# Grouping the part-array products in the order of a two-layer kernel on one core

## The chip, the cores and the metric

The kernel runs on one core of a Trainium2 chip. The metric is the device time of one execution in microseconds (us). TensorE is called PE here, VectorE DVE, ScalarE ACT, GpSimd POOL, SyncE SP.

## What is computed

Eight images of 256 channels by 64 x 64 go through two layers, all in f32.

- Layer 0: a group norm, q, k and v by one product with `w_qkv`, and local attention: each position attends with four heads to a 3 x 3 neighbourhood, softmax over the nine logits, a weighted sum of the values, an output projection, a residual.
- Layer 1: a group norm and a modulated deformable 3 x 3 convolution. A plain 3 x 3 conv gives 27 numbers for each position (18 offsets, 9 masks); for each of nine taps the four corners around the shifted position are gathered, blended by bilinear weights times the mask, and contracted with the weight; again a residual.

```
om  = conv3x3(x, w_off)                      # 18 offsets, 9 masks
v   = sum over 4 corners of x[corner] * weight * sigmoid(mask)
out = einsum('bckhw,ock->bohw', v, w)        # 9 taps, 256 x 256
```

## The kernel before

An image is worked on in eight chunks of 512 positions (8 rows of 64). `order_of_steps` writes one list of steps for all images, and every engine walks through the same list and does its part of each step, with semaphores between them. So the list is the order of every queue: SP's (L679), POOL's (L760), PE's (L789), ACT's (L1020) and DVE's (L1173).

**The main loop** is the deformable conv of image b: 144 pairs (two blocks of 128 gathered positions for one tap). For each pair the list holds `lerp` (DVE blends the four corners, L1436 and L1443), `turn` of the pair before (PE: the conv products of an earlier pair at L803, then four transposes of the blend at L1010; ACT evacuates them at L1169), the gather for a later pair (POOL, L784) and `scale` of the pair after next (ACT at L1158, or DVE at L1423 while the offset stage runs). In the text "a pair" on PE is L803 and L1010 together, and T with a number is a pair's turn.

**The fill** puts steps of the next image's `front` between these, twice in a pair: it takes steps until a budget, which grows with the pair, is used up. Each kind of step has a weight; empty steps (`hop`, `IDLE`) count too. The last image's conv has no front beside it, and the front of the first image runs alone at the start.

**A front** is layer 0 and then the offset stage. In layer 0 of a chunk:

- `xn` normalises the input (ACT, L1071), `qkv` makes q, k (PE, L841) and v (L844).
- `s` makes scores for one parity of key rows and one pair of heads: small products of 64 rows of the array (PE, L865; L869 zeroes what lies outside), and DVE multiplies them with a band (L1189) into buffer E. There are four such steps in a chunk, two for each parity.
- `ext` sums them to logits (PE, L880), ACT writes them to LS (L1028), `lt` transposes (PE, L890); softmax on DVE and ACT.
- `sel`, the placings, spread the attention weights over the key blocks (PE, L914, 32 rows of the array; DVE L1189), and `pv` multiplies them with the values (PE, L933, 64 columns of the array), one step for each pair of heads; ACT evacuates to ACX (L1028).
- `proj` is the projection (PE, L946). DVE adds the residual (L1227 adds that of layer 1).

The offset stage of a chunk: `pd` fills a padded normalised copy KP (ACT, L1122), `tp` transposes it for the gather table (PE, L962), `om` makes the 27 channels in three steps of 8, 8 and 2 products (PE, L977 and L984, 32 columns of the array at a time), `om.out` evacuates and writes the table (ACT, L1143; SP), `ot` transposes the offsets (PE, L994), and `w.pos` to `w.mix` make indices and weights (DVE, L1363 to L1411). Behind that stage stand the first scores of the image after.

Streams of steps are interleaved by `alternate` (L76), one step of each stream in turn. PSUM has six banks for this work (`NBANK`) and E six buffers; V, the blends, has six (`NV`), so DVE may be three pairs ahead of PE. The steps that the change touches, as they stand before it:

```
for hp in range(2):
    yield ("s", b, c, par, hp)
...
for hp in range(2):
    yield from hop(1 + alone)
    yield ("pv", b, c, hp)
...
for jj in range(3):
    yield ("om", b, c, jj)
    if jj == 0 and c + 1 < NCH:
        yield ("pd", b, c + 1)
```

Of the kernel before, what the change touches and what calls it, by code (L numbers as in the profile page):

```python
# [18 lines left out]
NCH = L // CH  # L19
# [15 lines left out]
LEAST = 4  # L35
# [14 lines left out]
WEIGHT = {"st1": 5, "n.aggr": 2, "n.mean": 1, "n.dev": 4, "n.var": 1, "n.root": 1, "n.fin": 2,  # L50
          "qkv": 6, "s": 5, "ext": 6, "lt": 3, "soft.max": 5, "soft.mix": 9, "soft.turn": 3, "sel": 5, "pv": 8,
          "proj": 7, "proj.end": 8, "tp": 7, "om": 7, "ot": 4, "w.pos": 5, "w.mix": 11}
# [31 lines left out]
                yield step  # L84


def order_of_steps(NB):


# [5 lines left out]
    def hop(n):  # L95
        for _ in range(n):
            yield IDLE
# [26 lines left out]
    def scores(b, c):  # L124
        for par in (ODD, EVEN):
            while par == EVEN and c + 1 < NCH and (b, c + 1) not in have_kv:
                yield IDLE
            for hp in range(2):
                yield ("s", b, c, par, hp)
        yield from hop(COLLECT)  # L130
        yield ("ext", b, c)
        have_logits.add((b, c))
        yield ("lg.out", b, c)
        yield from hop(TURN)
        yield ("lt", b, c)

    def soften(b, c):


        if c == 0:  # L140
            yield from hop(CHAIN)
        for kind in ("soft.max", "soft.exp", "soft.mix", "soft.turn", "soft.out"):
            yield (kind, b, c)
            yield from hop(CHAIN if kind == "soft.mix" and c in (0, NCH - 2) else HOP if kind == "soft.mix" and c == NCH - 1 else 0)

    def last_scores(b, c):

        yield from scores(b, c)
        yield IDLE
        yield from soften(b, c)  # L150

    def mix(b, c):
        alone = 0 if c < NCH - 1 else HOP if b == 0 else NEXT
        if c < NCH - 1:
            yield from soften(b, c)
        else:
            yield from hop(2)
        while c > 0 and (b, c - 1) not in have_x1:
            yield IDLE
        for hp in range(2):  # L160

            while hp == 1 and c + 1 < NCH and (b, c + 1) not in have_logits:
                yield IDLE
            for of in (OWN, BORDER):
                yield ("sel", b, c, of, hp)

                yield from hop(NEXT if c == NCH - 1 else 0)
        for hp in range(2):
            yield from hop(1 + alone)
            yield ("pv", b, c, hp)  # L170

    def project(b, c):
        for _ in range(PROJ):
# [8 lines left out]
    def first_scores(b):  # L182
        for _ in range(FIRST):
            yield IDLE
        yield from alternate(scores(b, 0), qkv(b, 1))

    def begin():
        for c in range(NCH):
            yield ("load_x", 0, c)
        yield from stats1(0)  # L190
        yield ("fold",)
        yield ("setup",)
        yield from norm(0, 0)
        yield ("load_late",)
        for n in range(NST):
            yield ("st1.load", 1, n)
        yield from qkv(0, 0)
        yield from first_scores(0)

    def layer0(b):  # L200
        for c in range(NCH):
            if b > 0 and c + 3 < NCH:
                yield ("load_x", b, c + 3)
            if c == NCH - 1 and b + 1 < NB:
                yield ("load_xn", b + 1)
            now = [mix(b, c)]
            if c + 2 < NCH:
                now.append(qkv(b, c + 2))
            if c + 1 < NCH:
                now.append(scores(b, c + 1) if c + 1 < NCH - 1 else last_scores(b, c + 1))  # L210
            if c > 0:
                now.append(project(b, c - 1))
            if b == 0 and c + 1 < NB:
                now.append(stats1(c + 1))
            yield from alternate(*now)
        if b == 0:
            yield from alternate(hop(LAST), norm(0, 1))
        yield from alternate(ending(b), qkv(b + 1, 0) if b + 1 < NB else iter(()))
# [7 lines left out]

    def offsets(b, c):
        yield ("tp", b, c)
        for jj in range(3):
            yield ("om", b, c, jj)  # L230
            if jj == 0 and c + 1 < NCH:
                yield ("pd", b, c + 1)
        yield ("om.out", b, c)
        if b + 1 < NB and 1 <= c <= 3:
            yield ("load_x", b + 1, c - 1)
# [8 lines left out]
    def offset_phase(b):  # L244

        before = iter(())
        yield ("pd", b, 0)
        yield from hop(HOP if b == 0 else NEXT)
        for c in range(NCH):
            yield from alternate(offsets(b, c), before)  # L250
            before = weights(b, c)
        yield from alternate(before, first_scores(b + 1) if b + 1 < NB else iter(()))

    def front(b):
        offsets_run[0] = False
        yield from layer0(b)
        offsets_run[0] = True
        yield from offset_phase(b)
        offsets_run[0] = False

    steps = list(begin())
    steps += list(front(0))
    weigh = lambda s: max(WEIGHT.get(s[0], 0), LEAST)

    sets = (have_kv, have_logits, have_x1)
    before = [set(v) for v in sets]
# [4 lines left out]
    for b in range(NB):  # L271
# [30 lines left out]
        steps.append(("turn", b, PAIRS - 1))  # L302
        steps.append(("conv.end", b))
        steps.extend(fr)
    return steps


def rotations(steps):
# [149 lines left out]
def build(nc, x, wqk, wv, wn, wkx, bkg, alpha, beta, wproj, woff, boff, wconv,  # L458
          ident, g8, selx, selp, band, selo, base, out):
    NB = x.shape[0]  # L460
    steps = order_of_steps(NB)
    banks, prods = rotations(steps)
    scaled = scale_counts(steps)
# [1065 lines left out]
```

## Time and profile before

| | us |
|---|---|
| median of three runs | 5198.9 |
| the three runs | 5205.23, 5197.9, 5198.9 |
| profiled execution | 5195.61 |
| its span | 5193.8 |
| mean granted TensorE clock (share of full speed) | 0.981 |
| busy: PE, DVE | 4836.9, 4393.1 |
| busy: ACT, POOL | 2249.7, 2260.3 |

The span is the time from the first to the last recorded instruction of one execution; it is 1.8 us less than that execution's own time. Busy times are of the whole span, over stages that have different limits, so a stage is judged by its own window. PE's busy time is modelled at its ends, since matmuls are pipelined: a full PE is not PE at its peak.

### The profile page before, as it was taken

What the parts mean: (1) busy time and instruction counts of PE and PEld (TensorE: products, weight loads), DVE (VectorE), ACT (ScalarE), POOL (GpSimd) and SP (SyncE); (2) the same over time, 40 slices, a digit from 0 to 9 for tenths busy, and PEclk for the clock granted to TensorE, in tenths of its full rate; (3) what the DMA queues carried; (4) which work ended last, traced back from release to release, by engine and by line L of the source; (5) the groups of instructions that cost most, each with busy time, mean ns of one, the idle gap of its engine ahead of it and who ended that gap; (6) DMA issues with size and microseconds to landing.
All of it is one profiled execution on the core that took longest, in us unless ns stands there. A gap on an engine that the chain in (4) does not pass through costs nothing. (4 is left out here: it accounts for less than half of the span.)

```text
span 5193.8 us, 79746 instructions
## 1 busy us (share of the span) xinstructions
PE 4836.9 (93%) x26576; PEld 2633.6 (51%) x26576; DVE 4393.1 (85%) x11210; ACT 2249.7 (43%) x5368; POOL 2260.3 (44%) x2311
## 2 busy tenths in 40 slices
PE   7889999999999999999999999999999999998888
PEld 4545554555545555455554555455554455544333
DVE  5758888888888888888889888898888888888888
ACT  2244444344443444434444444434444344444444
POOL 0004444444444444444444444444444444445665
PEclk9989999999999999999999999999999999999999
DMA  5447778888788787978789787897878878799998
GB/s 168 147 145 249 269 265 310 301 276 281 255 332 279 269 276 273 333 258 278 272 280 338 255 282 269 279 332 258 277 266 296 312 270 285 257 321 333 367 369 327
DMA packets 495153, 1455.13 MB, mean 280 GB/s; under 512 B 47636, under 2 KB 117660, under 8 KB 494492
## 3 DMA queue, kind: packets, MB, share of 16 engines
q0 software_dynamic: 331776, 1208.11, 66.8%
q1 hardware_dynamic: 162972, 241.94, 13.1%
q8 instruction: 216, 3.54, 0.3%
q14 instruction: 189, 1.55, 0.1%
HBM read 1313.27 MB, written 136.59 MB: 279 GB/s over the span
## 5 line engine op out<-in xcount | busy, mean ns | idle before, releaser
L784 POOL DMA_INDIRECT G<-table,IDX x2304 | 2259.4, 981 | 2894.4 <-DVE V L1443 2077.1
L803 PE MATMUL ps<-VT,s_wconv 128*128 128x512 f32 x4608 | 2272.2, 617 | 94.2 <-DVE R L1227 54.7
L1443 DVE SCALAR_TENSOR_TENSOR V<-G,WT,V 128x256 f32<-128x256 f32 x4608 | 2020.5, 479 | 123.3 <-DVE V L1443 2.8
L1169 ACT ACTIVATE VT<-ps 128x512 f32<-128x512 f32 x1152 | 686.9, 596 | 2339.4 <-PE ps L1010 1918.7
L803 PEld LDWEIGHTS ps<-VT,s_wconv 128*128 128x128 f32 x4608 | 823.3, 193 | 904.1 <-issue 866.2
L1436 DVE SCALAR_TENSOR_TENSOR V<-G,WT 128x256 f32<-128x256 f32 x2304 | 1008.2, 479 | 167.8 <-ACT G L1158 86.3
L1010 PEld LDWEIGHTS ps<-s_ident,V 128*128 128x128 f32 x4608 | 574.8, 143 | 728.3 <-issue 725.0
L1189 DVE TENSOR_TENSOR E<-ps,s_band 128x512 f32<-128x512 f32 x1024 | 649.8, 683 | 279.6 <-PE ps L865 156.1
L1158 ACT ACTIVATE G<-G,WT 128x256 f32<-128x256 f32 x1844 | 829.0, 498 | 31.2 <-DMA G<-table,IDX 21.1
L1010 PE MATMUL ps<-s_ident,V 128*128 128x128 f32 x4608 | 705.2, 276 | 68.4 <-DVE V L1443 49.4
L841 PE MATMUL ps<-XN,s_wqk 128*128 128x512 f32 x1024 | 490.9, 607 | 27.0 <-ACT XN L1071 26.5
L865 PE MATMUL ps<-QB,KP 64*128 64x256 f32 (+2 forms) x2944 | 298.1, 338 | 0.5 <-ACT VP L1048 0.5
L844 PE MATMUL ps<-s_wv,XN 128*128 128x292 f32 x1024 | 295.0, 417 | 0.0
L865 PEld LDWEIGHTS ps<-QB,KP 64*128 64x128 f32 x2944 | 234.1, 187 | 83.2 <-issue 69.6
L841 PEld LDWEIGHTS ps<-XN,s_wqk 128*128 128x128 f32 x1024 | 179.1, 191 | 189.2 <-issue 154.4
L933 PE MATMUL ps<-E,VP 128*64 128x64 f32 (+2 forms) x3008 | 246.5, 317 | 6.5 <-DVE E L1189 6.4
L977 PE MATMUL ps<-KP,s_woff 128*32 128x512 f32 x2048 | 245.4, 599 | 0.0
L946 PE MATMUL ps<-ACX,s_wproj 128*128 128x512 f32 x512 | 244.4, 600 | 0.0
L844 PEld LDWEIGHTS ps<-s_wv,XN 128*128 128x128 f32 x1024 | 179.6, 190 | 57.8 <-issue 20.6
L933 PEld LDWEIGHTS ps<-E,VP 128*64 128x64 f32 x3008 | 169.1, 139 | 68.5 <-issue 22.4
L1028 ACT ACTIVATE ACX<-ps 128x168 f32<-128x168 f32 (+1 forms) x384 | 112.3, 402 | 169.8 <-PE ps L933 134.7
L1122 ACT ACTIVATE KP<-X,gn 128x64 f32<-128x64 f32 (+1 forms) x352 | 171.1, 572 | 0.4 <-DVE gn L1288 0.4
(102 smaller groups left out, 2668.1 us busy)
## 6 DMA issues: line engine op xcount, KB each, us to landing
table<-E SPq DMA_DIRECT2D x256, 256.0 KB
G<-table,IDX POOLq DMA_INDIRECT x2304
X<-in_x SPq DMA_DIRECT2D x64, 512.0 KB
x<-X SPq DMA_DIRECT2D x64, 512.0 KB, 5.6
R<-x SPq DMA_DIRECT2D x64, 512.0 KB
out<-R SPq DMA_DIRECT2D x64, 512.0 KB
G<-in_x SPq DMA_DIRECT2D x56, 512.0 KB, 3.9
XN<-in_x SPq DMA_DIRECT2D x7, 512.0 KB
```

The costliest lines, as they stand in the source:

```text
L784: e.indirect_dma_start(G[a % NG][:, :], None, T[b % 2], bass.IndirectOffsetOnAxis(ap=IDX[:, col:col + 1], axis=0)).then_inc(d_g[a % NG], 16)
L803: mm = e.matmul(CV[oh][:, :], s_wconv[:, h, t, oh * P:(oh + 1) * P], VT[U % 2][:, h, :], start=(t == 0 and h == 0), stop=(t == 8 and h == 1))
L841: mm = e.matmul(bank[:, :], s_wqk[:, h, n * P:(n + 1) * P], XN[:, h, :], start=(h == 0), stop=(h == 1))
L844: mm = e.matmul(bank[:, 0:C + 36], XN[:, h, (n - 4) * P:(n - 3) * P], s_wv[:, h, :], start=(h == 0), stop=(h == 1))
L865: mm = e.matmul(to, k_view(g + t // 4)[part, hp, P * (t % 4):P * (t % 4) + P], QB[g % 2][part, hp, W * lo:W * hi], start=True, stop=True)
L933: mm = e.matmul(BK[banks.place[use]][64 * (h % 2):64 * (h % 2) + 64, W * lo:W * hi], VP[:, (4 * g + t) % NVT, 64 * h:64 * h + 64], E[prods ...
L1010: mm = e.transpose(BK[banks.place[use]][:, 2 * P * h + P * n:2 * P * h + P * n + P], V[(2 * M + n) % NV][:, h * P:(h + 1) * P], s_ident[:, :])
L1158: e.activation(G[a % NG][:, 0:C], G[a % NG][:, 0:C], ACT.Copy, scale=WT[:, col, 0:1]).then_inc(act_scale, 1)
L1169: e.activation(VT[U % 2][:, :, 2 * P * pair:2 * P * (pair + 1)], BK[banks.place[use]][:, :].rearrange("p (h n) -> p h n", h=2), ACT.Copy). ...
L1189: e.tensor_tensor(two_rows(E[prods.place[use[0], use[1], use[3]]][:, :], *to), two_rows(BK[banks.place[use]][:, :], 0, 4, 2), band, ALU.mu ...
L1436: e.scalar_tensor_tensor(vt[:, :], gt[:, C:2 * C], WT[:, col, 1:2], gt[:, 0:C], ALU.mult, ALU.add).then_inc(lerp[0], 1)
L1443: e.scalar_tensor_tensor(vt[:, :], gt[:, q * C:(q + 1) * C], WT[:, col, q:q + 1], vt[:, :], ALU.mult, ALU.add).then_inc(lerp[q - 1], 1)
```

## The change

A new form of step, `together`, holds several steps as one. `alternate` passes it as one turn, the fill takes it whole and counts the sum of its weights, and at the end `singly` flattens the list again, so every engine sees single steps as before. Three places use it. The two scores steps of one parity stand together. The two value products stand together, behind `hop(2 + alone)` where `hop(1 + alone)` stood ahead of each. The three parts of the offsets' products stand together, with the padded copy of the next chunk after the first. The placings (`sel`) stay single steps. No instruction of any engine is added or removed; lines behind the new functions move by 5 (L803 becomes L808).

```
+def together(*steps):
+    return ("together", steps)
+
+def singly(steps):
+    return [t for s in steps for t in (s[1] if s[0] == "together" else (s,))]
...
-            for hp in range(2):
-                yield ("s", b, c, par, hp)
+            yield together(*(("s", b, c, par, hp) for hp in range(2)))
...
-        for hp in range(2):
-            yield from hop(1 + alone)
-            yield ("pv", b, c, hp)
+        yield from hop(2 + alone)
+        yield together(*(("pv", b, c, hp) for hp in range(2)))
...
         yield ("tp", b, c)
-        for jj in range(3):
-            yield ("om", b, c, jj)
-            if jj == 0 and c + 1 < NCH:
-                yield ("pd", b, c + 1)
+        after = (("pd", b, c + 1),) if c + 1 < NCH else ()
+        yield together(("om", b, c, 0), *after, *(("om", b, c, jj) for jj in (1, 2)))
...
-    weigh = lambda s: max(WEIGHT.get(s[0], 0), LEAST)
+    weigh = lambda s: sum(max(WEIGHT.get(t[0], 0), LEAST) for t in singly([s]))
...
-    return steps
+    return singly(steps)
```

What PE does at the start of an image's offset stage, before (L819 is the last norm product, L803 and L1010 a pair, L962 the table transposes, L977 and L984 the offsets' products, L994 their transposition):

```order
L819 MATMUL ps<-gnt,s_g 128x2
L803 MATMUL ps<-VT,s_wconv 128x512 x2
L1010 MATMUL ps<-s_ident,V 128x128 x4
L803 MATMUL ps<-VT,s_wconv 128x512 x2
L1010 MATMUL ps<-s_ident,V 128x128 x4
L962 MATMUL ps<-s_ident,KP 128x128 x8
L977 MATMUL ps<-KP,s_woff 32x512 x16
L803 MATMUL ps<-VT,s_wconv 128x512 x2
L1010 MATMUL ps<-s_ident,V 128x128 x4
L984 MATMUL ps<-KP,s_woff 32x256 x4
L962 MATMUL ps<-s_ident,KP 128x128 x8
```

and now:

```order
L824 MATMUL ps<-gnt,s_g 128x2
L808 MATMUL ps<-VT,s_wconv 128x512 x2
L1015 MATMUL ps<-s_ident,V 128x128 x4
L967 MATMUL ps<-s_ident,KP 128x128 x8
L808 MATMUL ps<-VT,s_wconv 128x512 x2
L1015 MATMUL ps<-s_ident,V 128x128 x4
L982 MATMUL ps<-KP,s_woff 32x512 x16
L989 MATMUL ps<-KP,s_woff 32x256 x4
L808 MATMUL ps<-VT,s_wconv 128x512 x2
L1015 MATMUL ps<-s_ident,V 128x128 x4
L967 MATMUL ps<-s_ident,KP 128x128 x8
```

The first table transposes stand one pair earlier, and all products of a chunk stand in one run; the second chunk's transposes stand behind a pair of their own, where they directly followed the last part of the first chunk's products.

What ACT does behind the last chunk's value products, before (L1028 evacuates the value products, L1071 normalises the next image's first chunk, L1169 and L1158 belong to a pair):

```order
L1169 ACTIVATE VT<-ps 128x2x256
L1158 ACTIVATE G<-G,WT 128x256 x2
L1028 ACTIVATE ACX<-ps 128x8x22
L1028 ACTIVATE ACX<-ps 128x8x21 x2
L1071 ACTIVATE XN<-XN,gn 128x512 x2
L1169 ACTIVATE VT<-ps 128x2x256
L1158 ACTIVATE G<-G,WT 128x256 x2
```

and now:

```order
L1033 ACTIVATE ACX<-ps 128x8x22
L1033 ACTIVATE ACX<-ps 128x8x21 x2
L1174 ACTIVATE VT<-ps 128x2x256
L1163 ACTIVATE G<-G,WT 128x256 x2
L1076 ACTIVATE XN<-XN,gn 128x512 x2
L1174 ACTIVATE VT<-ps 128x2x256
```

The normalisation stands behind the evacuation and the scaling of the pair that PE does between the value products and q of the next image, where it stood ahead of them.

## Rows read from the trace of the kernel before

**Rows 1.** The page, its first section: busy time, share of the span, instructions.
```profile
PE 4836.9 (93%) x26576; PEld 2633.6 (51%) x26576; DVE 4393.1 (85%) x11210; ACT 2249.7 (43%) x5368; POOL 2260.3 (44%) x2311
```

**Rows 2.** Windows: length, then PE, PEld, DVE, ACT, POOL busy, granted clock, DMA share, GB/s.
```profile
2210.00:2739.00 529.00, 501.80 (x2728) 279.75 (x2727) 452.30 (x1088) 229.23 (x567) 237.80 (x244) 0.99 0.80 272
...
3377.00:3450.00 73.00, 73.00 (x444) 35.85 (x447) 69.48 (x248) 35.03 (x73) 32.51 (x34) 1.00 0.96 359
2557.40:2560.80 3.40, 3.40 (x8) 1.84 (x9) 3.29 (x8) 1.00 (x3) 0.00 (x0) 0.51 0.47 187
```

**Rows 3.** PE's timeline in layer 0: start, duration, what, [idle before].
```profile
2920.07 2.18 PE L865 MATMUL ps<-QB,KP 64*128 64x192 f32 x24
2922.18 1.98 PE L803 MATMUL ps<-VT,s_wconv 128*128 128x512 f32 x4
...
2924.43 0.39 PE L901 MATMUL ps<-s_idb,CB 128*128 128x128 bf16 x4
...
2981.95 1.20 PE L865 MATMUL ps<-QB,KP 64*128 64x192 f32 x12
2983.08 1.98 PE L803 MATMUL ps<-VT,s_wconv 128*128 128x512 f32 x4
```

**Rows 4.** PE's timeline at the start of the offset stage.
```profile
3359.37 1.88 PE L803 MATMUL ps<-VT,s_wconv 128*128 128x512 f32 x4
...
3363.50 1.09 PE L962 MATMUL ps<-s_ident,KP 128*128 128x128 f32 x8 [1.81 <-ACT KP L1122]
3364.53 3.64 PE L977 MATMUL ps<-KP,s_woff 128*32 128x512 f32 x32
3368.10 1.98 PE L803 MATMUL ps<-VT,s_wconv 128*128 128x512 f32 x4
...
3370.45 0.64 PE L984 MATMUL ps<-KP,s_woff 128*32 128x256 f32 x8
...
3376.06 1.07 PE L994 MATMUL ps<-s_selo,LS 128*128 128x27 f32 x8
```

**Rows 5.** ACT's timeline there.
```profile
3361.27 2.17 ACT L1122 ACTIVATE KP<-X,gn 128x512 f32<-128x512 f32 x4
```

**Rows 6.** DVE's timeline in the offset stage.
```profile
3377.17 0.19 DVE L1363 SCALAR_TENSOR_TENSOR SC<-s_base,ps 128x36 f32<-128x36 f32 x1 [2.23 <-PE ps L994]
...
3384.15 0.61 DVE L1423 TENSOR_SCALAR G<-G,WT 128x256 f32<-128x256 f32 x2
...
3387.24 0.61 DVE L1423 TENSOR_SCALAR G<-G,WT 128x256 f32<-128x256 f32 x2
...
3472.00 1.86 DVE L1443 SCALAR_TENSOR_TENSOR V<-G,WT,V 128x256 f32<-128x256 f32 x4
```

**Rows 7.** DVE's waits from 3377.5 to 3450: total, times, longest.
```profile
DVE V L1443 <- DVE V L1443: 0.5, 1, 0.5
```

**Rows 8.** PE's timeline near the end of the offset stage.
```profile
3474.94 0.60 PE L1010 MATMUL ps<-s_ident,V 128*128 128x128 f32 x4
```

**Rows 9.** Timelines of PE and ACT at the next image's first chunk.
```profile
3331.65 1.98 PE L841 MATMUL ps<-XN,s_wqk 128*128 128x512 f32 x4 [0.39 <-ACT XN L1071]
...
3330.11 1.49 ACT L1071 ACTIVATE XN<-XN,gn 128x512 f32<-128x512 f32 x2
3331.49 0.59 ACT L1169 ACTIVATE VT<-ps 128x512 f32<-128x512 f32 x1
3331.97 0.91 ACT L1158 ACTIVATE G<-G,WT 128x256 f32<-128x256 f32 x2
```

**Rows 10.** PE's waits from 2210 to 2739 (one image's layer 0): total, times, longest.
```profile
PE ps L890 <- ACT LS L1028: 4.6, 2, 3.1
...
PE ps L880 <- DVE E L1189: 1.7, 2, 1.5
```

**Rows 11.** Timelines of PE and DVE behind two waits of chunks 5 and 6.
```profile
2558.11 3.25 PE L803 MATMUL ps<-VT,s_wconv 128*128 128x512 f32 x4
...
2657.60 1.29 DVE L1189 TENSOR_TENSOR E<-ps,s_band 128x512 f32<-128x512 f32 x2 [1.55 <-PE ps L914]
```

## The prediction

> **What bounds the kernel now.** I read the page's busy shares first, then the windows stage by stage, then TensorE's timeline, then who waits for whom. By the shares [rows 1] TensorE (PE) has 4836.9 us of the span of 5193.8 and VectorE (DVE) 4393.1. An average says little here, so the windows decide [rows 2]: in one image's layer 0 beside the deformable conv (529 us) PE is busy 501.8 and DVE 452.3, so PE's time counts there, apart from stretches in which DVE makes it wait. In the middle of the offset stage (73 us) both seem full, PE 73.0 and DVE 69.5. PE's ends are modelled, so its 73.0 proves nothing; DVE's longest wait there is 0.5 us [rows 7], while a transpose of PE begins 1.1 us after the blend that it needs is done (3473.86 to 3474.94) [rows 6, 8]. So DVE sets that stage's pace, and PE can win at most those 1.1 us there. There are seven fronts beside a conv, one front alone at the start, and one last conv without a front.
>
> **What a merge is worth.** From one conv or transpose (full array) into a product that uses part of the array, and back, costs time. Leaving: two scores steps in one run (24 matmuls) take 2.11 us to the next conv, one step alone (12) 1.13 [rows 3]; 2 x 1.13 - 2.11 = 0.15. Entering: a pair (conv and transposes) takes 2.25 us to the next full-array work [rows 3], 2.35 to a product of 32 columns [rows 4]; 0.10. So 0.25 us for each excursion that goes. I take it for the value products and the offsets' products too; the bounds are 0.15, if entering is hidden, and 0.35.
>
> **How many go.** Counted in the order, the runs of scores fall from 216 to 127, of value products from 98 to 64, of offsets' products from 154 to 64. With the placings and extractions as neighbours, excursions fall by 215: 15 in the first front, 29 in each of the next six, 26 in the seventh, which I treat like the six. At full worth 215 x 0.25 = 54 us, 1.0%. Of the 29, 13 lie in the offset stage and 4 in stretches where DVE is the bound; those I cost at nothing: DVE's blends (3.09 us a pair, 3384.15 to 3387.24 [rows 6], against 2.25 on PE) hide them. If that cover is gone they are worth 17 x 0.25 x 7 = 30 us. **Term 1: 12 x 0.25 x 7 = -21.0 us. Term 2, the first front: 15 x 0.25 = -3.8.**
>
> The matmuls themselves, the DMAs and the gathers stay the same in number; a gather still follows its pair, so POOL's and SP's queues move only with the pairs.
>
> **The offset stage starts later.** PE's first table transposes wait for ScalarE's normalised copy, which ends at 3363.4 [rows 5] and lets PE go at 3363.50 [rows 4]. Before, one pair (from 3359.37) fills part of that wait and 1.81 us stay. In the new order the transposes stand ahead of that pair, ScalarE's order is the same, so PE stands from 3359.37 to 3363.50, 4.1 us. From there to the first offsets' transposition's end: wait 4.13, table transposes 1.03, pair 2.25, products 4.2 (3.57 to the next conv [rows 4], and the last part 0.6), pair 2.25, transposes 1.0, pair 2.25, products of the next chunk 4.2, pair 2.25, transposition 1.07; 24.6 us, against 17.8 before (3359.37 to 3377.13). It is 6.8 later. DVE waits for just that step (2.23 us) [rows 6]; it has one more pair of blends to do meanwhile, 3.1, and the 1.1 of slack at the end of the stage: 6.8 - 3.1 - 1.1 = +2.6 per image. And after a long wait the granted clock falls: in rows 2, 0.51 in a window behind a wait of 3.1 us [rows 10], the lower of the two levels (1.2 GHz), and the conv there takes 3.25 instead of 1.98 [rows 11, 3]: +1.3. I take the drop here, since 4.1 is above 3.1. **Term 3: (2.6 + 1.3) x 7 = +27.3.** Bounds: -1.1 x 7 (DVE caught up, slack won) and +5.2 x 7.
>
> **The next image's first normalised chunk.** Now PE does a pair between the last value products and q of the next image and waits 0.39 us for ScalarE [rows 9]. In the new order ScalarE has the evacuation and scaling of that pair ahead of the normalisation, since they stand in the order before it: it can only begin when the pair's transposes are done. PE then waits 0.6 (transposes [rows 8]) + 0.48 + 0.91 + 1.49 [rows 9] - 0.5 that PE would need anyway = 3.0, 2.6 more. Clock drop as above, 1.3 (bounds 0 and 1.3). **Term 4: 3.9 x 7 = +27.3.**
>
> **Waits that get cover.** The extraction of chunk 0 waits 1.5 us for DVE's band products [rows 10]; a pair now lies between. **Term 5: -1.5 x 7 = -10.5.** Chunk 5's logit transposes wait 3.1 for ScalarE [rows 10] and are followed by the slow conv; one more pair stands between now, so 2.25 go, and with them the drop, 1.27. **Term 6: -3.5 x 7 = -24.6**; bounds 0 (the wait moves on) and -4.4. At chunk 6's second placing DVE waits 1.55 [rows 11]; a pair and a transposition lie between in the new order. **Term 7: -1.55 x 7 = -10.9**, bounds 0 and -1.55.
>
> **DVE's longer block.** Four score products stand in one block on DVE; each two take 1.29 [rows 11]. Where DVE isn't ahead, the next blend comes up to 1.3 late; I take the middle, 0.65. **Term 8: +4.6.** Longer holds of banks I cost at nothing: six banks turn over and a wait for one would show as a wait for ScalarE, which is idle over half the span (2249.7 of 5193.8).
>
> **Sum.** -21.0 - 3.8 + 27.3 + 27.3 - 10.5 - 24.6 - 10.9 + 4.6 = -11.6 us. The profiled run took 5195.6 outside the profiler's span of 5193.8: 5184.0. The median of the runs is 3.3 above the profiled run: **5187 us**, 0.2% faster. About 0.2% (10.4 us) is what a measurement of this kernel can tell from no change, so the forecast lies on that border.
>
> **A rule that speaks against the change.** DVE's share of 85% [rows 1] stands against weight loads of 51% on PE. By the Trainium skill (Perfetto Trace Analysis, Identifying the Most-Contended Engine) the engine to improve is the one with the highest occupancy, and for TensorE matmul busy time is no measure, its weight-load share is. By that DVE is the bound throughout, and PE's savings are worth nothing: terms 1 and 2 fall away. What rows say: in layer 0 DVE stands idle 77 of 529 us and PE 27 [rows 2], so I keep them; in the offset stage row and rule agree, and I don't count them.
>
> **Rivals.**
> - *Forecast*, the sum above: 5187, own range 5175 to 5200. Chance 0.40.
> - *The clock holds*: the waits of 4.1 and 3.0 us come without the drop. For: after the wait of 1.81 at this place the next conv takes 1.98 [rows 4], the usual. Against: the window at 0.51 behind 3.1 us. The two drops of terms 3 and 4 go: 2 x 1.3 x 7 = 18.2; 5169. Chance 0.15.
> - *PE sets the pace in the offset stage too*: DVE makes up the late start. For: PE is full there and 1.1 behind. Against: DVE's waits. Then 30 more, and term 3's 2.6 x 7 = 18 go: 5139. Chance 0.13.
> - *Slower: the waits of chunks 5 and 6 stay, or move to the next step*. They belong to one mechanism: DVE's block of four products and ScalarE's evacuation, which follow the longer run of PE, end as much later as the pair covers. It decides when the chain from scores to logits grows by 2.25 us or more. For: one run is 1 us longer and DVE gets 1.3 more ahead of the last band product, 2.3 in all. Against: the extraction has a pair of its own. Terms 6 and 7 fall away, +35: 5222. Chance 0.20.
> - *The rule*: PE's time counts nowhere. -11.6 + 24.8 = +13: 5212. Chance 0.08. The skill's rule is the one told above.
> - *Nothing happens*: the order of the steps is the only edit; if each excursion costs nothing and the waits balance, 5199. The order on PE does change, so 0.04.
>
> **How the numbers follow.** Faster by over 0.2% (below 5188.5): the two faster rivals, 0.28, and 0.18 of the forecast, 0.46. Within 0.2%: 0.22 of the forecast and 0.04, 0.26. Slower: 0.20 + 0.08 = 0.28. The range from 5150 to 5230 takes in all cases but the third, and the far bounds of terms 3 and 6; that leaves out 0.13 and some 0.05.
>
> **What would show it.** On PE's timeline the run of products between two pairs should be 32 and 8 matmuls of the offsets, and a scores run 24 where 12 stood; the run's time to the next conv 2.1, not 2.3. At the start of the offset stage a wait of about 4.1 for ScalarE's copy instead of 1.8, then a conv of 3.2 instead of 2.0, and DVE waiting 3.7 more. At q of the next image a wait of 3.0 instead of 0.4. The waits of the logit transposes (3.1) and of DVE at the placing (1.5) should be gone. In the offset stage DVE's busy time should stay 69 to 70 of 73. The prediction is wrong if the offset stage gets shorter, if the wait for the normalised chunk doesn't appear, or if chunk 5's wait is still there.

## The result: 1.4% slower

The changed kernel takes 5276.05 us (median of six runs, 5259.71 to 5280.2) where the kernel before took 5202.06 beside it; the ratio is 1.0138, with a 95% interval from 1.0121 to 1.0155. The forecast was 5187 us with a range up to 5230. The profiled execution took 5273.49 us, its span is 5271.6, its mean granted clock 0.970 (0.981 before).

The page after, first section, answers to [rows 1]:

```profile
PE 4821.5 (91%) x26576; PEld 2664.1 (51%) x26576; DVE 4397.1 (83%) x11210; ACT 2251.5 (43%) x5368; POOL 2277.0 (43%) x2311
```

The instructions are the same in number. PE is busy 15 us less, DVE 4 us more, and the span is 78 us longer: PE stands still for longer. Where, by windows cut at the same pairs of one image in both traces (T4, T94, T106, T136, and T4 of the next image; columns as in [rows 2]). Before:

```profile
2291.59:2682.05 390.46, 373.38 (x2134) 209.79 (x2133) 341.90 (x792) 174.08 (x438) 180.15 (x184) 0.99 0.80 270
2682.05:2732.59 50.54, 48.20 (x217) 26.10 (x216) 40.17 (x92) 21.75 (x53) 23.08 (x24) 1.00 0.84 298
2732.59:2860.22 127.63, 124.50 (x726) 61.65 (x724) 116.68 (x405) 59.04 (x123) 55.25 (x58) 1.00 0.92 340
2860.22:2915.76 55.54, 51.19 (x249) 29.08 (x248) 40.71 (x102) 20.02 (x47) 23.93 (x24) 1.00 0.71 241
```

and the changed kernel:

```profile
2317.01:2708.91 391.90, 367.97 (x2134) 209.07 (x2133) 340.79 (x789) 173.56 (x438) 181.91 (x183) 0.99 0.79 268
2708.91:2768.69 59.78, 52.43 (x218) 27.85 (x216) 41.28 (x95) 21.82 (x53) 23.66 (x25) 0.91 0.74 256
2768.69:2906.46 137.77, 126.83 (x725) 65.06 (x724) 119.52 (x412) 59.79 (x123) 56.75 (x60) 0.95 0.91 317
2906.46:2958.60 52.14, 50.10 (x249) 29.27 (x248) 38.45 (x96) 20.04 (x47) 22.63 (x23) 1.00 0.77 257
```

The second window holds the next image's first q, the third the offset stage. In both PE stands still for longer and its clock falls (0.91, 0.95), and the two lose 19 us, more than the 17 of the whole image; the last window is 3.4 shorter. As a mean of five images, between the same pairs: layer 0 (T4 to T94) 390.5 before and 393.7 after, the next stretch 50.6 and 56.2, the offset stage 127.8 and 136.4, the end 55.8 and 52.5; together +14.1 us per image. In layer 0, by the same mean, PE is busy 3.0 us less (373.9 and 370.9) and stands still 6.3 us more (16.6 and 22.9). The first front ends 15 us earlier than before, by the first conv products (414.47 and 399.31).

PE's waits over the span, before and then after (total, times, longest):

```profile
PE ps L803 <- DVE R L1227: 54.7, 26, 5.2
...
PE ps L890 <- ACT LS L1028: 31.7, 18, 3.1
...
PE ps L841 <- ACT XN L1071: 26.5, 28, 2.9
...
PE ps L962 <- ACT KP L1122: 17.5, 8, 3.6
```

```profile
PE ps L808 <- DVE R L1232: 89.3, 31, 5.7
...
PE ps L846 <- ACT XN L1076: 41.7, 14, 5.2
PE ps L895 <- ACT LS L1033: 34.8, 26, 2.8
...
PE ps L967 <- ACT KP L1127: 30.5, 8, 4.0
```

Three waits grew by over 10 us: for the residual sum R (+35), for the normalised chunk XN (+15), for the padded copy KP (+13). The second and third are the prediction's terms 4 and 3. The first was not in it. The wait for LS, which it expected to shrink, grew by 3. PE's timeline shows the three in one image, the last of them in the offset stage, where a conv waits until DVE has added the residual of the chunk before:

```profile
2738.10 3.78 PE L846 MATMUL ps<-XN,s_wqk 128*128 128x512 f32 x4 [5.11 <-ACT XN L1076]
2741.67 3.08 PE L808 MATMUL ps<-VT,s_wconv 128*128 128x512 f32 x4
...
2775.05 1.97 PE L967 MATMUL ps<-s_ident,KP 128*128 128x128 f32 x8 [3.96 <-ACT KP L1127]
2776.82 2.58 PE L808 MATMUL ps<-VT,s_wconv 128*128 128x512 f32 x4
...
2865.14 1.04 PE L967 MATMUL ps<-s_ident,KP 128*128 128x128 f32 x8
2871.00 3.75 PE L808 MATMUL ps<-VT,s_wconv 128*128 128x512 f32 x4 [4.82 <-DVE R L1232]
2874.55 1.06 PE L1015 MATMUL ps<-s_ident,V 128*128 128x128 f32 x4
2875.54 4.44 PE L982 MATMUL ps<-KP,s_woff 128*32 128x512 f32 x32
2879.81 0.60 PE L989 MATMUL ps<-KP,s_woff 128*32 128x256 f32 x8
2880.34 1.98 PE L808 MATMUL ps<-VT,s_wconv 128*128 128x512 f32 x4
```

Behind each wait a conv takes 2.6 to 3.8 us instead of 1.98, and behind the last one the run of offsets' products 4.44 instead of 3.64. DVE then waits for PE, though PE had just been waiting for DVE (DVE's timeline):

```profile
2883.61 0.19 DVE L1368 SCALAR_TENSOR_TENSOR SC<-s_base,ps 128x36 f32<-128x36 f32 x1 [2.82 <-PE ps L999]
```

### The profile page after: what moved, and what is told of

Same layout as the page of the kernel before. It is cut to its first block and busy times, and to the rows that moved or that the text cites. A ratio compares the mean times of both kernels' runs of the same rounds, so it can differ in the third digit from the quotient of the medians.

```text
span 5271.6 us, 79746 instructions
## 1 busy us (share of the span) xinstructions
PE 4821.5 (91%) x26576; PEld 2664.1 (51%) x26576; DVE 4397.1 (83%) x11210; ACT 2251.5 (43%) x5368; POOL 2277.0 (43%) x2311
## 5 line engine op out<-in xcount | busy, mean ns | idle before, releaser
L808 PE MATMUL ps<-VT,s_wconv 128*128 128x512 f32 x4608 | 2289.0, 621 | 129.2 <-DVE R L1232 89.3
L808 PEld LDWEIGHTS ps<-VT,s_wconv 128*128 128x128 f32 x4608 | 836.8, 195 | 916.9 <-issue 873.2
L870 PE MATMUL ps<-QB,KP 64*128 64x256 f32 (+2 forms) x2944 | 280.0, 335 | 1.2 <-ACT ACX L1033 1.2
```

The source lines that it names most:

```text
L808: mm = e.matmul(CV[oh][:, :], s_wconv[:, h, t, oh * P:(oh + 1) * P], VT[U % 2][:, h, :], start=(t == 0 and h == 0), stop=(t == 8 and h == 1))
L870: mm = e.matmul(to, k_view(g + t // 4)[part, hp, P * (t % 4):P * (t % 4) + P], QB[g % 2][part, hp, W * lo:W * hi], start=True, stop=True)
```

## Experiments

The kernel before was run beside each of the four groups and took 5226, 5210, 5228 and 5228 us there, so ratios are compared. A ratio's step of 0.001 is 5.2 us, and each has an interval of about 0.0015 to either side. Lengths of stages come from one trace of each kernel; between groups they carry that difference too, some 3 us per image where it is 24.

**One group at a time.** Each kernel keeps one grouping and has the other two as before; the fourth keeps all three, but for `b == 0` alone.

```
# offsets alone: scores (and values likewise) again
for hp in range(2):
    yield ("s", b, c, par, hp)
...
# first front alone
if b == 0:
    yield together(...)
else:
    for hp in range(2):
        yield ("s", b, c, par, hp)
```

> Only the offsets' products stand together (scores and values single). In the order the first table transposes stand behind their pair, as before, and the pair between the values and the normalisation is as before. Theory (the loss comes from a few long waits of PE at fixed places and from the slower clock behind each, not from the grouping): the waits of about 4 us at the table transposes and at the next image's q are absent; the runs in the offset stage still go faster than DVE, so the wait of PE's conv for the residual sum of chunk 7 is there (4 to 5 us, conv behind it above 3 us). Per image -0.5 to +2; total 5202 -2 to +14, that is 5200 to 5216. Rival (long runs of part-array products cost time by themselves): the whole loss of the offset stage, 8.6 us per image, stays: about 5260.

Measured 1.0073 (1.0056 to 1.0090). Above what was expected. The long waits at tables and at q are absent, as expected, but for one of 5.1 us at q in one image. The wait for the residual sum is shorter than expected, 2.0 us in five of six images; the conv behind it takes 3.2, and the offsets' products behind that 3.64 as usual. So the 4.8 us of the changed kernel don't come from the offsets' runs alone. On DVE, in the changed kernel, the residual sum (L1232) starts behind the whole chain that makes the last chunk's weights:

```profile
2866.73 0.18 DVE L1368 SCALAR_TENSOR_TENSOR SC<-s_base,ps 128x36 f32<-128x36 f32 x1
...
2870.04 0.21 DVE L1416 TENSOR_TENSOR WT<-SC,WT 128x36 f32<-128x36 f32 x1
2870.17 0.68 DVE L1232 TENSOR_TENSOR R<-ps,R 128x512 f32<-128x512 f32 x1
```

With the offsets alone it starts behind the first four operations of that chain, ahead of the other sixteen:

```profile
2856.42 0.20 DVE L1377 TENSOR_SCALAR SC<-SC 128x72 f32<-128x72 f32 x1
2856.53 0.68 DVE L1234 TENSOR_TENSOR R<-ps,R 128x512 f32<-128x512 f32 x1
2857.13 0.19 DVE L1387 CAST SC<-SC 128x72 int32<-128x72 f32 x1
```

This is one more step that changed its place. The sixteen take 3.0 us, and the changed kernel's wait is 2.8 longer; no run moves this step alone. The offset stage is 1.9 us longer per image than in the kernel with only the first front grouped (130.1 against 128.2); the rest is spread over all stages and isn't explained.

> Only the scores stand together. In this order the normalisation of the next image again stands behind a pair's evacuation and the first table transposes again stand ahead of their pair. Theory: 13 excursions per image less at 0.22 (-20 us), 8 in the first front (-2), +4.8 us per image at the next image's q (+29 in six images), +3.7 at the first table transposes (+26); no long wait for the residual sum: about 5235. Rival (these two places are cheap, the loss sits in the values and offsets): about 5180.

Measured 1.0175 (1.0162 to 1.0188), more than the whole change. The two places behave as expected (the offset stage takes 136.6 us), but layer 0 is 11 us longer than before, and 9 longer than in the kernel with only the first front grouped, which ran on the same chip; the theory had nothing there. One image's layer 0, to be held against the first window of before above:

```profile
2339.07:2739.65 400.58, 375.07 (x2133) 211.40 (x2132) 341.01 (x789) 173.63 (x438) 181.29 (x183) 0.97 0.77 262
```

Thirteen excursions of PE are gone in this image and PE is busy 1.7 us more, at a clock of 0.97 instead of 0.99; the larger part is that it stands still 8 us longer. Most of that is waiting for logits, 8.7 us in this window against 3.1 before, with the longest wait, 5.5, at those of chunk 7:

```profile
PE ps L898 <- ACT LS L1036: 8.7, 3, 5.5
```

> Only the two value products stand together. In this order the first table transposes stand ahead of their pair, the normalisation has two pairs of cover. Theory: 5 excursions per image less (-8 us), first table transposes +3.7 per image (+26), no long wait at q: about 5220. Rival (that place is cheap): 5194.

Measured 0.9998 (0.9988 to 1.0007): better than expected by 19 us. Layer 0 is 3.4 us shorter than before and 5 us shorter than in the kernel with only the first front grouped, which ran on the same chip (3.6 without one long image of that kernel, 399.0 where the others take 390.0 to 391.3). The prediction's term 6 is in there: the waits for LS fall from 31.7 us to

```profile
PE ps L898 <- ACT LS L1036: 12.1, 11, 1.5
```

The offset stage lost 5.9 us against before, more than the theory's 3.7.

> All three groupings in the first front alone (no conv runs beside it); from the second image on all single. Theory: the first front ends 14 us earlier, as in the changed kernel, and nothing gives it back: 5188. Rival (the gain of the first front is lost again in the first image's conv, which then waits for its gathers): 5200.

Measured 0.9995 (0.9981 to 1.0009). The first conv starts 10 us earlier than in the trace of before, but the time can't be told from no change: that is the rival's 5200, and the theory's 5188 (0.9973) lies outside. What gives the gain back was not isolated.

**The three waits, one at a time.** Each is the changed kernel with one edit behind the planner, on the flat list of steps. The first two move one step per image:

```
def move(s, behind):
    steps.remove(s)
    steps.insert(steps.index(behind) + 1, s)
...
# tables: behind the pair that they had been moved ahead of
at = steps.index(("tp", b, 0))
move(steps[at], next(s for s in steps[at:] if s[0] == "turn"))
...
# normalisation: directly behind the last value products
move(("xn", b, 0), ("pv", b - 1, NCH - 1, 1))
```

> The changed kernel with one step moved in each image: the first table transposes stand behind the pair that they had been moved ahead of. The changed kernel stands at 1.0138 of before. Theory (they wait 4.1 us there instead of 2.0, the conv behind is slow, and DVE, which sets the pace of the offset stage, never makes the late start good): 5 to 6 us per image come back, -35 to -40 us, ratio 1.006 to 1.007. Rival (DVE is ahead by its buffers, the offset stage gives the late start back anyway): ratio stays 1.013 to 1.014.

Measured 1.0091 (1.0077 to 1.0105), 24 us less than the changed kernel, 3.5 us per image. Less than the theory, clearly not the rival. The waits for KP are halved:

```profile
PE ps L976 <- ACT KP L1136: 15.4, 8, 3.1
```

> The changed kernel with one step moved in six images: the next image's first normalisation stands directly behind the last value products, ahead of the pair that follows. Theory (the 4.3 us wait at q and the slow stretch behind it come from that position on ScalarE alone): q waits about 1 us, -4 us per image, -24 us, ratio 1.009. Rival (the wait moves on to the next step that needs DVE): 1.013 to 1.014.

Measured 1.0093 (1.0079 to 1.0107), 23 us less, 3.9 per image in six images, as the theory had it. The waits for XN:

```profile
PE ps L854 <- ACT XN L1084: 22.0, 11, 3.0
```

The third fills PE's wait with work that nobody needs:

```
if u == 64 and pair == 1 and b + 1 < NB:
    need_bank(e, ("vt", M))
    for n in range(5):
        e.matmul(BK[banks.place["vt", M]][:, :], s_wqk[:, 0, 0:P], s_wqk[:, 1, :], start=True, stop=True)
```

> The changed kernel, and while PE waits for the residual sum of the next to last chunk in the offset stage (4.8 us) it makes five products of constants into a bank that is overwritten afterwards. Theory (the slow conv and the slow offsets' products behind that wait come from PE having stood still, and DVE waits 2.8 us for them): the granted clock stays at full, the conv takes 2.0 instead of 3.75 us, the 40 products 4.2 instead of 4.9, 2 to 3 us per image, -14 to -20 us, ratio 1.010 to 1.011. Rival (the slow stretch comes from something else, or DVE does not need the time): 1.013 to 1.014.

Measured 1.0114 (1.0098 to 1.0129), 12.5 us less than the changed kernel, 1.8 per image; the two intervals just overlap, so the size is uncertain. Nothing is taken out, five products are added in each of seven images, and the kernel is not slower, by the ratio faster. PE's timeline (L1009 are the added products), to be held against the one of the changed kernel above:

```profile
2869.02 4.46 PE L1009 MATMUL ps<-s_wqk 128*128 128x512 f32 x10
2873.99 1.96 PE L808 MATMUL ps<-VT,s_wconv 128*128 128x512 f32 x4 [0.52 <-DVE R L1236]
2875.78 0.60 PE L1019 MATMUL ps<-s_ident,V 128*128 128x128 f32 x4
2876.31 3.64 PE L982 MATMUL ps<-KP,s_woff 128*32 128x512 f32 x32
```

and the granted clock of the stretch behind the wait, in the changed kernel first, then in this one:

```profile
2871.00:2880.30 9.30, 9.30 (x48) 3.27 (x48) 8.99 (x24) 1.57 (x3) 3.83 (x4) 0.67 0.68 214
```

```profile
2874.00:2884.00 10.00, 10.00 (x66) 4.76 (x67) 9.69 (x28) 2.53 (x5) 4.19 (x5) 1.00 0.68 223
```

The conv takes 1.96 instead of 3.75, the products 3.64 instead of 4.44, and DVE's wait for the transposition behind is gone. So here it is PE's standing still that makes the stretch behind it slow. The Trainium skill (TensorE: Matmul & The Clock Gate, Part 1: The HAM clock gate) says that the array's default is the throttled clock and that activity releases it; this trace agrees, 0.67 behind the wait and 1.00 behind the filled one.

> The changed kernel with the three single repairs together: first table transposes behind their pair, normalisation directly behind the value products, and the constants' products in the wait for the residual sum. Each alone came 0.0047, 0.0045 and 0.0024 below the changed kernel's 1.0138. Theory (three separate waits at three places): they add up, 1.002, with the rest in layer 0. Rival (one chain, so that what one gives back the next would have given too): not below 1.007.

All three edits together: 1.0033 (1.0020 to 1.0046). By adding up it would be 1.0022, which lies in the interval; the rival's 1.007 doesn't. The first two are separate losses. With them alone the sum would be 1.0046, which the interval reaches too, so that the third adds to them isn't shown by this run. About three quarters of the loss are undone; of the rest the next kernels show more.

**What the groups are worth when the moved steps stand right.** The values alone, with the table transposes moved as above:

> Only the value products together, which measured 0.9998 of before, and the first table transposes behind their pair. Theory: layer 0 keeps its 5 us per image, and the 5.5 us that the offset stage lost come back: -38 us, ratio 0.992 to 0.993. Rival (the gain of layer 0 is only time that DVE's pace takes back at the offset stage, whatever the order there): 0.999 to 1.000.

Measured 0.9962 (0.9948 to 0.9976): 19 us less than the values alone, half of what the theory had, and faster than before. The offset stage is back at 128.9 us (133.7 with the tables ahead), at a clock of 1.00; one image's stage:

```profile
2733.46:2862.29 128.83, 124.42 (x725) 61.63 (x724) 116.74 (x405) 59.27 (x123) 55.43 (x58) 1.00 0.92 336
```

Scores and values, with offsets single and both moves:

> Scores and values together, the offsets' products single; first table transposes behind their pair, normalisation directly behind the value products. Theory (offsets' runs in the offset stage, where DVE sets the pace, buy only a wait for the residual sum and the slow stretch behind it, some 4 us per image): 28 us less than the grouped offsets with the same two moves (1.0046 by adding up), so 0.999 to 1.000. Rival (grouped offsets are worth their 12 excursions at 0.22 even there): 1.007.

Measured 1.0000 (0.9986 to 1.0014). As the theory had it, offsets' products that stand single are better than grouped ones, by 24 us from the 1.0046 that was added up; that is twice what filling the residual's wait gave back. But scores and values together are worse than the values alone (0.9962).

The values everywhere, and the other two groups in the first front alone (`if b == 0`):

> Values together everywhere and scores and offsets together in the first front alone; first table transposes behind their pair. The same without the first front measured 0.9962. Theory: the first front's 11 us, of which the run with it alone kept about 7: 0.995. Rival (nothing of it is kept): 0.996.

Measured 0.9943 (0.9923 to 0.9964), the lowest ratio of all, 5202 us beside 5228. It can't be told from the 0.9962 without the first front.

The same, and the scores of each image's first chunk together (`if b == 0 or c == 0`), with the normalisation and the logits of chunk 5 moved back as well:

> As the kernel with values and first front, and the scores of each image's first chunk together as well (they lie where the extraction of that chunk waits 1.5 us for DVE); three steps moved so that the normalisation, the first table transposes and the logits of chunk 5 keep their places. Theory: 2.4 us per image less in the last stretch of the conv, as in the changed kernel (T136 to T143): -17 us, 0.992. Rival (as in the next image's layer 0 the score runs delay DVE, and it is lost there): 0.995.

Measured 0.9948 (0.9930 to 0.9967): nothing more, as the rival had it. In the traces the end of the conv is 1.7 us shorter and the offset stage 2.4 longer (means of five images).

**Why grouped scores lose in layer 0.** The traces pointed to two places where other steps had changed their pair: chunk 0's softmax transposes (T5 to T9) and chunk 7's extraction and logits (T85 to T92). The next kernels take scores and values with both moves (1.0000) and put these steps back, in six images, behind the pairs where they stood before (`a` is the image whose conv runs beside), for instance:

```
move(("soft.turn", b, 0), ("lerp", a, 7))
move(("sel", b, 0, OWN, 0), ("lerp", a, 8))
...
move(("ext", b, 7), ("lerp", a, 88))
move(("lg.out", b, 7), ("soft.turn", b, 6))
move(("lt", b, 7), ("lerp", a, 90))
```

> Scores and values together with the two repairs (1.0000 of before), and the softmax transposes and first placings of chunk 0 put back to the pairs where they stood before. Theory (the grouped scores cost nothing; what is lost in layer 0 is lost where other steps changed their pair): the slow stretch and the wait from T6 to T8, 3 us per image, go: -18 us, ratio 0.9965. Rival (DVE's longer block of four products delays the blends wherever it stands): 1.000.

Measured 1.0002 (0.9992 to 1.0013).

> The same base, and the extraction of chunk 7, its logits and the placings of chunk 6 put back to the pairs where they stood before. Theory: the waits at the logit transposes (2.2) and the placing behind (1.1) and the slow stretch go, 2 to 3 us per image, -12 to -18 us, ratio 0.997 to 0.998. Rival: 1.000.

Measured 1.0059 (1.0047 to 1.0071): slower.

> Both put back. Theory: they add up, 0.994. Rival (DVE's block is the cause): 1.000.

Measured 1.0050 (1.0032 to 1.0067).

> Both put back, and the offsets' products of the first front together as well. Theory: the offsets' merges of the first front, some 5 of its excursions, -1 to -3 us: 0.993 to 0.994, level with the values and first front (0.9943). Rival: 1.000.

Measured 1.0041 (1.0027 to 1.0055).

None comes to its theory: putting these steps back doesn't undo the loss. One image's layer 0 of the second of these kernels:

```profile
2303.85:2700.35 396.50, 372.19 (x2134) 209.99 (x2133) 340.90 (x789) 174.00 (x438) 182.32 (x183) 0.98 0.77 264
```

PE is busy 372.2 us, 1.2 less than before, in a window 6 us longer, so it stands still 7 us more. The rival, DVE's block of four products, would give 1.000 for the second and third kernel too, so it isn't shown either. The granted clock doesn't separate slow from fast. With the values alone and the tables later, faster than before, layer 0's clock is 0.980 as a mean of five images, below the changed kernel's 0.983; one image:

```profile
2293.48:2682.09 388.61, 372.68 (x2133) 210.51 (x2132) 341.49 (x792) 174.10 (x438) 181.19 (x184) 0.98 0.80 271
```

What separates them is PE's standing still. As a mean of five images it is 16 to 18 us in every kernel whose scores stand single (all but the first front, or all but chunk 0), and 22 to 26 in every kernel with all scores together.

It goes with something that the waits of the other engines show. ScalarE evacuates the logits when PE's extraction releases it. In the changed kernel the extraction of chunk 5 ends at 2580.43; ScalarE, idle, begins 5.9 us later, and PE's transposes of a blend, whose bank by the kernel's rotation held these logits, then wait for ScalarE:

```profile
2578.48 1.95 PE L885 MATMUL ps<-E,s_selx 128*32 128x176 f32 x48
...
2587.19 0.66 PE L1015 MATMUL ps<-s_ident,V 128*128 128x128 f32 x4 [1.12 <-ACT LS L1033]
```

```profile
2586.28 0.85 ACT L1033 ACTIVATE LS<-ps 128x176 f32<-128x176 f32 x3 [6.24 <-remote]
```

"Remote" is a release that the profile puts down to no instruction. ScalarE's waits for logits that end so, in the same image's layer 0, before, in the changed kernel, with the scores alone, and in the second of the kernels above; with the values alone there is none:

```profile
ACT LS L1028 <- remote: 6.2, 1, 6.2
ACT LS L1033 <- remote: 18.2, 3, 6.3
ACT LS L1036 <- remote: 18.6, 3, 6.4
ACT LS L1059 <- remote: 18.6, 3, 6.4
```

All kernels with all scores together have two to four such waits in each image, the others none to two. Why the release comes late there stays open, and no run changes it alone.

## Why the prediction was wrong

- **The price of an excursion** (0.25 us) nearly held where it can be read: one run of 40 offsets' products takes 4.01 us to the next conv in the changed kernel (2779.76 to 2783.77 on PE's timeline, three rows that stand here),

```profile
2779.76 3.64 PE L982 MATMUL ps<-KP,s_woff 128*32 128x512 f32 x32
2783.22 0.61 PE L989 MATMUL ps<-KP,s_woff 128*32 128x256 f32 x8
2783.77 1.98 PE L808 MATMUL ps<-VT,s_wconv 128*128 128x512 f32 x4
```

  where the same products in two runs took 3.57 and some 0.6 [rows 4]. In layer 0, where 14 of the 29 excursions of an image go, PE is busy 3.0 us less, 0.21 each, at nearly the same clock (means of five images, 0.985 and 0.983).
- **Term 3**, the offset stage's start: the wait is there as forecast (3.96 in the row, 4.1 forecast); the conv behind it takes 2.58, not 3.2. Undoing it gave 3.5 us per image in the changed kernel and 2.7 with the values alone; the forecast was 3.9. Right, a little large.
- **Term 4**, the normalised chunk: 3.9 us per image forecast, 3.9 measured by undoing it, in six images and not seven. The wait is 2.9 in two of five images, as worked out (3.0), and 4.5 to 5.2 in the other three, among them the row above; in that one ScalarE's evacuation of the value products began late, for a reason that the trace doesn't name.
- **The step that failed first** is the sentence that the 13 excursions saved in the offset stage cost nothing, since DVE's blends hide them. They weren't gained, which was right, but they weren't free. The stage got 8.6 us longer where term 3 had 3.9. What PE gained came back as a wait for the residual sum: 2.0 us with the offsets alone, 4.8 in the changed kernel, where the residual sum also stands later in DVE's order, a move that the prediction didn't price; behind that the clock was at 0.67, and PE became late for DVE. Filling the wait gave back 1.8 us per image. With the offsets single in place of grouped and the wait so avoided, the ratio falls from 1.0046 (worked out: the changed kernel's less the two moves) to 1.0000; that is 24 us, 3.4 per image.
- **The step that failed most** is layer 0: terms 1, 6, 7 and 8 had it 7.4 us per image shorter (21.0 + 24.6 + 10.9 - 4.6 = 51.9 us in seven images); it was 3.2 longer. Term 1's saving came: 3.0 us of PE's busy time forecast and 3.0 measured. What failed is the account of the waits. Terms 6 to 8 had them fall by 4.4 us per image, with every other wait of layer 0 unchanged; PE's standing still rose by 6.3. Chunk 5's wait of 3.1 did go (1.1 is left, at the transposes before), but others came with the grouped scores: late releases of the logits of more chunks, and waits for banks, which the prediction had cost at nothing (PE's transposes of blends wait 2.1 us for ScalarE's logits in the changed kernel's first window above, and not at all before).
- **Term 5** came, and was too small: the wait at the extraction of chunk 0 is gone, and the stretch that holds it is 3 to 4 us shorter in every kernel with all scores grouped (55.8 to between 52.2 and 52.5, mean of five images), where 1.5 was forecast.
- **Term 2**, the first front, was too small: its end comes 15 us earlier instead of 3.8. Alone, it can't be told from nothing at the kernel's end (7 us by the medians).
- **The rival "slower"** named the waits of chunks 5 and 6 and gave 5222. Its sign was right, and its mechanism in part: chunk 5's wait went, but waits for logits and banks came elsewhere, and the other losses weren't in it.
- **The rule of the Trainium skill** (Perfetto Trace Analysis, Identifying the Most-Contended Engine) says to optimise the engine with the highest occupancy first. As the prediction read it, PE's savings would be worthless, 5212. In the offset stage the trace agrees. It doesn't in layer 0: with the values alone it got shorter at the same DVE work, 342.0 us against 341.9 in the first window of before:

```profile
2302.82:2690.09 387.27, 372.01 (x2134) 209.87 (x2133) 341.97 (x794) 174.10 (x438) 182.27 (x184) 0.98 0.80 273
```

In sum: the price and the two delays were sized well. Two steps failed: that savings hidden behind DVE cost nothing, and that no wait but the listed ones would change. None of the three signs that were to show the prediction wrong appeared; they watched places, and the loss arose elsewhere.

## What to carry to other kernels

A gain on an engine in a stage that another one bounds isn't always merely lost: here it collected into a wait, and TensorE's clock fell behind it (0.67), so ask of each hidden saving where the waiting will take place and what stands right behind. When a planner places steps by weights, grouping some of them moves others; list the steps whose place has changed, on every engine's queue, and price those as carefully as the edit itself, or move them back and group only what pays (here the value products, with the table transposes moved back: 0.4% faster). And a saving in busy time counts only if the waits stay: in layer 0 PE saved 3.0 us of work and stood still 6.3 us longer.

## What the runs showed unexpectedly

Five useless products of 0.9 us each, in a wait of 4.8 us, didn't slow the kernel and by the ratios made it 12.5 us faster over seven images. Grouping the scores alone cost 1.75%, more than the whole change, although PE had 13 switches fewer per image to make. And with the scores grouped, ScalarE stood idle while logits were ready by PE's timeline: waits of up to 6.4 us, three in an image, whose end the profile puts down to no instruction.
